# Fourteen products of zeros on TensorE ahead of its first real product, in an eight-core audio tower kernel

## The chip, the cores and the metric

The kernel runs on the eight cores of one Trainium2 chip, each of which works on one sample of the batch of eight; the cores exchange nothing. The metric is device time in microseconds of the slowest core, as a median over several executions. A core has five engines that run their own instruction streams and meet at semaphores: TensorE (PE), VectorE (DVE), ScalarE (ACT), GpSimd (POOL) and SyncE (SP), the last of which here only issues DMA transfers.

## The reference, cut to what matters

Each sample is an array of 128 channels by 750 time steps. The tower adds five stages into one residual stream `h` of 750 x 256:

```python
h = _L0_tok_ref(x, W, b)                       # smoothing along time, both ways, then a projection to 256
h = h + _L0_attn_ref(_layernorm(h), ...)       # causal attention, 16 heads
h = h + _L0_ffn_ref(_layernorm(h), ...)        # 8 experts, the best one per row
h = h + _L1_attn_ref(_layernorm(h), ...)       # causal attention with rotary positions
h = h + _L1_ffn_ref(_layernorm(h), ...)        # a product in 8-bit steps
```

The change lies ahead of the first stage, which is

```python
def step(carry, xi):
    carry = ALPHA * xi + (1.0 - ALPHA) * carry
    return (carry, carry)
fwd = _ewma_scan(xt)
bwd = _ewma_scan(xt[::-1])[::-1]
ewma = jnp.moveaxis((fwd + bwd) * 0.5, 0, 1)
return jnp.einsum('btc,dc->btd', ewma, W) + b
```

## The kernel before, in words

The 750 rows are cut into six blocks of 125 (`TB`), and these into three parts of two blocks (`NP`, `BP`). The order of all steps on every engine is laid down ahead of time by a planner; each engine walks its own list (`walk`) and waits at semaphores. PSUM has five banks for the general products (`bank0` to `bank4`), two score banks (`st[0]`, `st[1]`), which the attention scores use in turn and which nothing touches before the attention, and one bank `acc` for the sums over values.

What happens in the first 17 us, with the lines of the listing:

- SP issues the loads (`load`, L786 to L791): the sample `x` into `parts`, the projection's weights into `w_first`, the bias `b_tok`, the weights `w_qvk` and the last piece of the mask `causal`.
- POOL sets constants (L1349 to L1363), casts `w_first`'s identity part into `identb` (L1366), and then waits for `causal` and casts it into `maskb` (L1370). Only behind that, in its own order, stand the small steps of the first norm: `veps` (L1386) and `rstd` (L1390).
- ACT fills three rows of `kp` with ones (L1182), and has nothing else to do until the first transposed block.
- DVE sets `acc` to zero (L1434), waits for the sample, makes two end values (L1440, L1441) and the two scans along time, forward (L1444) and backward (L1445), into `hidden`.
- PE waits for the forward scan and the weights and begins the step `tok` (L860 to L870): for each part, two products with the forward scan and two with the backward scan add up in one bank. A product in 32-bit floats is two instructions in the trace, so the 12 products are 24 rows of L869: eight for a part, and of the first eight the last four also wait for the backward scan.
- DVE adds the bias and writes the residual `res` (L1474), takes the statistics of the norm (L1486, L1490), and, when POOL has made `rstd`, writes the normed rows of the first part into `xn` (L1498). The tensor `xn` is not written by anything before this.
- PE transposes `xn` (L849), ACT copies the result into `xt` (L1187), PE multiplies it by `w_qvk` (L1132), and the attention begins.

The lists of DVE and POOL begin with a function `load` that is called ahead of `walk`; PE has none before the change.

Of the kernel before, what the change touches and what calls it, by code (L numbers as in the profile page):

```python
# [19 lines left out]
BF16 = mybir.dt.bfloat16  # L20
# [7 lines left out]
TB = 125  # L28
# [7 lines left out]
ALPHA = 0.1  # L36
EPS = 1e-5
MAGIC = 1.5 * 2.0 ** 23
INT8_MAX = 127.0
NEG = -1e30  # L40
TWO_ONES = 1.0 + 2.0 ** -9 - 2.0 ** -16
# [40 lines left out]
SBANKS = 2  # L82
# [187 lines left out]
def blocks_of(p):  # L270
    return range(BP * p, BP * (p + 1))
# [279 lines left out]
def tower(nc, x, first, b_tok_in, wqvk_in, causal_in, misc_in, wo0_in, w1_in, w2_in, wqkv_in, wo1_in, rhs_in, out):  # L551
    ctx = ExitStack()
    with ctx:
        def sb(name, shape, dt=F32):
            return ctx.enter_context(nc.sbuf_tensor(name, shape, dt))

        def sem(name):
            return ctx.enter_context(nc.semaphore(name))
# [53 lines left out]
        xn = sb("xn", [TB, NT, D])  # L612
# [41 lines left out]
        st = [ctx.enter_context(nc.psum_tensor(f"st{i}", [128, 512], F32)) for i in range(SBANKS)]  # L654
# [11 lines left out]
        s_b2 = sem("b2_split")  # L666
        s_scaled = sem("w1_scaled")
        s_zeroed = sem("sums_zeroed")
        s_ends = sem("ends_set")
        s_scan = sem("scanned")  # L670
        s_stats = [sem(f"norm{n}_stats") for n in range(5)]
# [67 lines left out]
        def filled(ins, s):  # L739
            ins.then_inc(full[PLACES[s][0]], 1)  # L740
# [12 lines left out]
        def walk(engine, doing):  # L753

            for s in ORDER[engine]:
                doing[s[0]](s, *s[1:])
# [8 lines left out]
        def qb(p):  # L765

            return xn[:, BP * p, :].bitcast(BF16).rearrange("p (t d) -> p t d", t=BP)

        def q_last(t):

            return xn[:, t, 0:D // 2].bitcast(BF16)
# [69 lines left out]
        def _(pe):  # L841
            mm = nc.tensor.matmul
# [317 lines left out]
            def shiftpe(s, layer, r, half):  # L1160
# [4 lines left out]
                for k in range(GH * BP):  # L1165
# [2 lines left out]
                                               identb[0:TB, 0:TB])  # L1168
                filled(last, s)

            walk("PE", {"pack1": pack1, "qk0": qk0, "pack": pack, "shiftpe": shiftpe, "aofirst": aofirst, "wofirst": wofirst, "turnlast": turnlast, "aolast": aolast, "wolast": wolast,
                  "qtlast": qtlast, "ffnlast": ffnlast, "tok": tok, "xt": xt_, "qk": qk, "v": v, "bias1": bias1, "max": max_, "shift": shift, "scores": scores,
                  "values": values, "turn": turn, "ao": ao_, "wo": wo, "logit": logit, "mask": mask, "w1": w1, "w2": w2,
# [256 lines left out]
        def _(dve):  # L1430
            v = nc.vector

            def load():
                v.memset(acc[:], 0.0).then_inc(s_zeroed, 1)  # L1434

            def scan(s):
# [30 lines left out]
            def part(buffer, p):  # L1467
                return buffer[:, BP * p:BP * (p + 1), :]
# [59 lines left out]
            def max_(s, layer, r, u):  # L1528
                i, h, nh, k0, n = UNITS[r][u]
                _, h0, _ = ROUNDS[r]  # L1530
                slot = (layer * NR + r) % 2
                o = await_full(dve, s)
                to = mx[:, slot, h - h0:h - h0 + nh, i % BP] if i < SPLIT else mx2[:, h - h0, i % BP, min(k0, 1):min(k0, 1) + 1]
                if nh == 1 and k0 + n == (i + 1) * TB:

                    if layer == 0:
                        dve.wait_ge(s_load["causal"], 16)
                        dve.wait_ge(s_zeros, 1)
                    ins = v.tensor_tensor_reduce(o[0:TB, 0:n], o[0:TB, 0:n], causal[:, SPLIT * TB - n:SPLIT * TB], 1.0,  # L1539
                                                 NEG, ALU.add, ALU.max, to)  # L1540
                else:
                    ins = v.tensor_reduce(to, o[0:TB, 0:nh * n].rearrange("p (h t) -> p h t", h=nh), AX.X, ALU.max)  # L1542
                consumed(ins, s)
                if u == len(UNITS[r]) - 1:
                    split_maxima(s, layer, r)
# [80 lines left out]
            def rhs(s):  # L1626
# [5 lines left out]
                dve.wait_ge(s_rhs, 1)  # L1632
                v.tensor_scalar(r_abs[:, 1, :], r_abs[:, 0, :], 1e-12, 1.0 / INT8_MAX, ALU.max, ALU.mult).then_inc(s_rhs, 1)
                dve.wait_ge(s_rhs, 2)
                v.reciprocal(r_abs[:, 2, :], r_abs[:, 1, :]).then_inc(s_rhs, 1)
                dve.wait_ge(s_rhs, 3)
                for c in range(KC):
                    v.tensor_scalar(rhs_t[:, c, :], rhs_t[:, c, :], r_abs[:, 2, c:c + 1], INT8_MAX, ALU.mult, ALU.min)
                    last = v.tensor_scalar(r_diag[:, c, :], identf, r_abs[:, 1, c:c + 1], None, ALU.mult)
                last.then_inc(s_rhs, 1)  # L1640
                dve.wait_ge(s_rhs, 4)
                v.tensor_scalar(rhs_t[:], rhs_t[:], -INT8_MAX, MAGIC, ALU.max, ALU.add).then_inc(s_rhs, 1)
                dve.wait_ge(s_rhs, 5)
                v.tensor_scalar(rq_t, rhs_t[:], MAGIC, None, ALU.subtract).then_inc(s_rhs, 1)

            def quant(s, p):
# [3 lines left out]
                dve.wait_ge(s_amax, 3 * p + 1)  # L1650
                v.tensor_scalar(am[:, 1, at], am[:, 0, at], 1e-12, 1.0 / INT8_MAX, ALU.max, ALU.mult).then_inc(s_amax, 1)
                dve.wait_ge(s_amax, 3 * p + 2)
                v.reciprocal(am[:, 2, at], am[:, 1, at]).then_inc(s_amax, 1)
                dve.wait_ge(s_amax, 3 * p + 3)
                for t in blocks_of(p):
                    last = v.tensor_scalar(xh[:, t, :], xn[:, t, :], am[:, 2, t:t + 1], INT8_MAX, ALU.mult, ALU.min)
                last.then_inc(s_quant, 1)
                dve.wait_ge(s_quant, 3 * p + 1)
                v.tensor_scalar(part(xh, p), part(xh, p), -INT8_MAX, MAGIC, ALU.max, ALU.add).then_inc(s_quant, 1)
                dve.wait_ge(s_quant, 3 * p + 2)  # L1660
                v.tensor_scalar(qb(p), part(xh, p), MAGIC, None, ALU.subtract).then_inc(s_quant, 1)

# [10 lines left out]
            def store(s, p):  # L1673
                await_done(dve, ("ffn", p))
                v.tensor_tensor(part(res, p), part(res, p), part(xh, p), ALU.add).then_inc(s_out, 1)  # L1675

            load()
            def step(ins, t):
                ins.then_inc(s_tail[t], 1)
# [23 lines left out]
            def quantlast(s, t):  # L1703
# [8 lines left out]
                dve.wait_ge(s_tail[t], TAIL_SCALED)  # L1712
                step(v.tensor_scalar(xh[:, t, :], xh[:, t, :], -INT8_MAX, MAGIC, ALU.max, ALU.add), t)  # L1713
                dve.wait_ge(s_tail[t], TAIL_ROUNDED)
                step(v.tensor_scalar(q_last(t), xh[:, t, :], MAGIC, None, ALU.subtract), t)

# [124 lines left out]
```

## Time and profile before

| | |
|---|---|
| time, median of 3 executions | 304.77 us (304.16, 304.77, 313.1) |
| the profiled execution's own time | 302.74 us |
| its span on the slowest core (core 6) | 301.0 us |
| spans of the eight cores | 297.0 to 301.0 us |
| instructions on the slowest core | 6560 |
| TensorE products of the program in that span | 2420 rows |

A span runs from a core's first to its last instruction; the profiled time is 1.7 us longer than the longest span. Rows of the trace give the start and the duration of an instruction, the engine, the line, what is written and read, how many instructions a row joins (x), and in brackets how long the engine sat idle before it and whose work ended that. Products follow each other in a pipeline, so one lasts longer than the distance to the next; the pace is read from first and last starts. PEclk is the clock that the throttle granted, 1.00 being 2.4 GHz and 0.50 being 1.2 GHz.

### The profile page before, as it was taken

Reading aid. Unit: us, or ns where it says so; the run is one execution under the profiler, and the core shown is the slowest. Engines: PE = TensorE matmul, PEld = TensorE weight load, DVE = VectorE, ACT = ScalarE, POOL = GpSimd, SP = SyncE. Lnnn points to the kernel's source line nnn. Section 1 sums busy time; section 2 is a strip of 40 time slices with the busy share of each in tenths; the row PEclk is TensorE's granted clock in tenths of the full one; section 3 lists DMA queues with packets and bytes.
Section 4 is the critical chain, followed back from the end, with each engine's and each line's share of the span. In section 5 each row is a group of like instructions: output and inputs, shape, how many; then the busy total and the mean of one; then the engine's idle time right before and its main releaser. Section 6 shows DMA issues by size and latency. Waiting matters only on the chain. (4 is left out here: it accounts for less than half of the span.)

```text
span 301.0 us, 6560 instructions; the slowest of 8 cores (297.0 to 301.0 us)
## 1 busy us (share of the span) xinstructions
PE 266.6 (89%) x2420; PEld 184.1 (61%) x2420; DVE 226.3 (75%) x685; ACT 191.0 (63%) x329; POOL 68.4 (23%) x127
## 2 busy tenths in 40 slices
PE   0968999999999999999978999799899999999932
PEld 0737986576656675666746598765666765675410
DVE  4658778987879999600688599759994998995684
ACT  8677567577757645868065383583877778884611
POOL 9360003314111122500155100222021212120220
PEclk9999999999999999999998799989999999999975
DMA  7300696793000000000000004700253000000011
GB/s 103 105 0 0 141 216 124 146 299 118 2 3 1 2 2 2 4 0 2 0 0 1 0 2 113 177 21 0 83 151 80 0 2 3 0 18 20 1 34 37
DMA packets 10737, 15.15 MB, mean 50 GB/s; under 512 B 1378, under 2 KB 8528, under 8 KB 10704
## 3 DMA queue, kind: packets, MB, share of 16 engines
q1 hardware_dynamic: 10596, 14.69, 19.7%
q8 instruction: 20, 0.33, 0.5%
q14 instruction: 13, 0.11, 0.1%
q10 hardware_dynamic: 108, 0.02, 0.0%
HBM read 10.84 MB, written 3.84 MB: 49 GB/s over the span
## 5 line engine op out<-in xcount | busy, mean ns | idle before, releaser
L1240 ACT ACTIVATE probs<-st 125x500 f32<-125x500 f32 x168 | 91.2, 586 | 36.5 <-PE st L962 33.3
L1539 DVE CUSTOM_DVE_ANT_0 bank<-bank,causal 125x500 f32<-125x500 f32 (+1 forms) x128 | 76.6, 628 | 8.7 <-PE bank L931 8.1
L931 PE MATMUL bank<-kp,qp 96*125 96x250 bf16 (+1 forms) x384 | 68.5, 268 | 1.2 <-ACT qp L1187 0.3
L962 PE MATMUL st<-qp,kp 99*125 99x250 bf16 (+1 forms) x384 | 60.2, 265 | 3.0 <-ACT probs L1240 2.3
L1405 POOL TENSOR_SCALAR_AFFINE_SELECT probs<-probs 125x500 f32<-125x500 f32 x48 | 30.8, 645 | 132.2 <-ACT probs L1240 132.2
L931 PEld LDWEIGHTS bank<-kp,qp 96*125 96x125 bf16 x384 | 42.7, 136 | 24.7 <-issue 11.2
L980 PE MATMUL acc<-probs,va 125*17 125x250 f32 (+1 forms) x768 | 53.1, 355 | 0.1
L962 PEld LDWEIGHTS st<-qp,kp 99*125 99x125 bf16 x384 | 39.2, 137 | 14.5 <-ACT probs L1240 11.4
L1542 DVE TENSOR_REDUCE mx<-bank 125x1 f32<-125x250 f32 (+2 forms) x88 | 41.6, 483 | 7.6 <-PE bank L935 3.8
L1187 ACT ACTIVATE qp<-bank 3x1000 bf16<-3x1000 bf16 (+1 forms) x28 | 27.4, 994 | 9.0 <-PE bank L1167 6.8
L1187 ACT ACTIVATE xt<-bank 128x500 f32<-128x500 f32 (+4 forms) x24 | 12.8, 533 | 24.3 <-PE bank L849 14.4
L1503 DVE TENSOR_TENSOR res<-bank,res 125x256 f32<-125x256 f32 x20 | 8.3, 418 | 24.5 <-PE bank L1042 16.4
L980 PEld LDWEIGHTS acc<-probs,va 125*17 125x17 f32 x768 | 14.0, 96 | 14.7 <-issue 10.1
L1386 POOL TENSOR_SCALAR veps<-mv 125x2 f32<-125x2 f32 x14 | 3.5, 251 | 71.6 <-DVE mv L1490 71.5
L1539 DVE DVE_READ_ACCUMULATOR2_ANT mx<- 125x1 f32 x128 | 18.0, 140 | 0.0
L1049 PE MATMUL bank<-w_qkv,xt 128*125 128x512 f32 x24 | 12.7, 679 | 2.1 <-ACT va L1187 2.0
L869 PE MATMUL bank<-w_first,hidden 128*125 128x256 f32 x24 | 7.1, 465 | 7.0 <-DVE hidden L1444 7.0
L1167 PE MATMUL bank<-identb,ms 125*3 125x125 bf16 x160 | 12.2, 227 | 0.8 <-ACT qp L1187 0.4
L1187 ACT ACTIVATE os<-acc 128x250 f32<-128x250 f32 x24 | 9.2, 383 | 5.3 <-PE acc L980 5.1
L857 PE MATMUL bank<-w_o,xt 128*125 128x256 f32 x40 | 11.4, 414 | 0.9 <-ACT xt L1187 0.9
L1030 PE MATMUL bank<-xt,w 128*128 128x250 f32 x48 | 12.0, 380 | 0.2 <-ACT hidden L1263 0.2
L1041 PE MATMUL bank<-w,hidden 128*125 128x256 f32 x48 | 11.4, 383 | 0.6 <-issue 0.6
(184 smaller groups left out, 394.6 us busy)
## 6 DMA issues: line engine op xcount, KB each, us to landing
spread<-parts SPq DMA_DIRECT2D x8, 375.0 KB, 4.6
qp<-spread SPq DMA_DIRECT2D x24, 125.0 KB, 3.1
kp<-spread SPq DMA_DIRECT2D x24, 125.0 KB, 3.9
w<-in_w SPq DMA_DIRECT2D x2, 512.0 KB, 7.8
w_qvk<-in_wqvk SPq DMA_DIRECT2D x1, 768.0 KB, 9.2
w_qkv<-in_wqkv SPq DMA_DIRECT2D x1, 768.0 KB, 10.6
w_o<-in_wo SPq DMA_DIRECT2D x2, 256.0 KB, 8.2
misc<-in_misc SPq DMA_DIRECT2D x1, 506.0 KB, 5.7
```

What stands on the lines that cost most here:

```text
L857: last = mm(o[0:TB, 0:D], xt[:, c, t * TB:(t + 1) * TB], weights[:, c], start=(c == 0), stop=(c == KC - 1))
L931: last = mm(o[0:TB, j * n + k:j * n + k + w], qp[0:KROWS, p, h0 + j, i % BP * TB:(i % BP + 1) * TB], kp[layer][0:KROWS, (k0 + k) // TP, h0 ...
L962: last = mm(st[n % SBANKS][0:TB, j * nq:(j + 1) * nq], kp[layer][:, kb // BP, h, kb % BP * TB:(kb % BP + 1) * TB], qp[:, p, h, TP - nq:TP] ...
L980: last = mm(acc[32 * j:32 * j + DH + 1, a % ABANKS, TP - nq:TP], va[layer][:, kb, g * GH + j, :], probs[:, n % RING, j * nq:(j + 1) * nq], ...
L1030: mm(to, w_1[:, k, m * 128:(m + 1) * 128], xt[:, k, tokens(p)], start=(k == 0), stop=False)
L1049: last = mm(o[0:TB, :], xt[:, c, t * TB:(t + 1) * TB], w_qkv[:, c, 0:2 * D], start=(c == 0), stop=(c == KC - 1))
L1167: last = nc.tensor.transpose(low_view(s)[KROWS:SROWS, k * 128:k * 128 + TB], ms[:, rr % 2, at:3 * n:n], identb[0:TB, 0:TB])
L1187: return nc.scalar.activation(o, i, ACT.Copy)
L1240: nc.scalar.activation(probs[:, chunk % RING, half * 500:(half + 1) * 500], st[n % SBANKS][0:TB, 0:500], ACT.Exp, scale=scale).then_inc(s_ ...
L1405: g.affine_select(out=o, in_=o, compare_op=ALU.is_ge, fill=0.0, base=0, pattern=[[0, GH], [1, TB]], channel_multiplier=-1).then_inc(s_mask ...
L1539: ins = v.tensor_tensor_reduce(o[0:TB, 0:n], o[0:TB, 0:n], causal[:, SPLIT * TB - n:SPLIT * TB], 1.0, NEG, ALU.add, ALU.max, to)
L1542: ins = v.tensor_reduce(to, o[0:TB, 0:nh * n].rearrange("p (h t) -> p h t", h=nh), AX.X, ALU.max)
```

## The change

Ahead of its list, PE waits for a new semaphore and issues fourteen products. Both operands are the first block of `xn`, read as 512 columns of bf16 on 125 partitions; the results go in turn into the two score banks and are not read by anything. DVE sets that block of `xn` to zero as its first instruction, ahead of the zeroing of `acc`, and raises the semaphore. Nothing else is added, removed or put in another order.

```diff
@@
+IDLE_PRODUCTS = 14
...
+        s_idle = sem("idle_operand_set")
...
+            idle = xn[:, 0, :].bitcast(BF16)
+            pe.wait_ge(s_idle, 1)
+            for i in range(IDLE_PRODUCTS):
+                mm(st[i % SBANKS][0:TB, :], idle[:, 0:TB], idle, start=True, stop=True, skip_group_check=True)
             walk("PE", {"pack1": pack1, "qk0": qk0, ...
...
             def load():
+                v.memset(xn[:, 0, :], 0.0).then_inc(s_idle, 1)
                 v.memset(acc[:], 0.0).then_inc(s_zeroed, 1)
```

PE's list at its start, before the change; `scanned` counts the scans that are done, and x counts products of the program, each two rows in the trace if its operands are 32-bit floats:

```order
L840 UNCONDITIONAL_BRANCH [waits barrier_Pool_Activation_PE_DVE_SP_release]
L869 MATMUL bank<-w_first,hidden 125x256 [waits scanned,loaded_first]
L869 MATMUL bank<-w_first,hidden 125x256
L869 MATMUL bank<-w_first,hidden 125x256 [waits scanned]
L869 MATMUL bank<-w_first,hidden 125x256 x5
L869 MATMUL bank<-w_first,hidden 125x256 [waits bank3_done]
```

And with the change, where L1176 is the line of the new products and L871 the old L869:

```order
L842 UNCONDITIONAL_BRANCH [waits barrier_Pool_Activation_PE_DVE_SP_release]
L1176 MATMUL st<-xn 125x512 [waits idle_operand_set]
L1176 MATMUL st<-xn 125x512 x13
L871 MATMUL bank<-w_first,hidden 125x256 [waits scanned,loaded_first]
L871 MATMUL bank<-w_first,hidden 125x256
L871 MATMUL bank<-w_first,hidden 125x256 [waits scanned]
```

The first real product now stands behind fourteen others on its engine, and these behind one wait for DVE. DVE's list at its start, before the change:

```order
L1429 UNCONDITIONAL_BRANCH [waits barrier_Pool_Activation_PE_DVE_SP_release]
L1434 MEMSET acc 128x512
L1440 TENSOR_SCALAR hidden<-parts_0 128x1 [waits constants_set,loaded_x]
L1441 TENSOR_SCALAR hidden<-parts_0 128x1
L1444 SCALAR_TENSOR_TENSOR hidden<-decay,hidden,parts_0 128x749 [waits ends_set]
```

And with the change:

```order
L1435 UNCONDITIONAL_BRANCH [waits barrier_Pool_Activation_PE_DVE_SP_release]
L1440 MEMSET xn 125x256
L1441 MEMSET acc 128x512
L1447 TENSOR_SCALAR hidden<-parts_0 128x1 [waits constants_set,loaded_x]
L1448 TENSOR_SCALAR hidden<-parts_0 128x1
L1451 SCALAR_TENSOR_TENSOR hidden<-decay,hidden,parts_0 128x749 [waits ends_set]
```

One memset stands ahead of the old one; the wait for the sample is third instead of second.

## Rows read from the trace of the kernel before

**Rows 1.** The page's head and its table of engines: busy us, share, instructions.

```profile
span 301.0 us, 6560 instructions; the slowest of 8 cores (297.0 to 301.0 us)
...
PE 266.6 (89%) x2420; PEld 184.1 (61%) x2420; DVE 226.3 (75%) x685; ACT 191.0 (63%) x329; POOL 68.4 (23%) x127
```

**Rows 2.** Timeline of core 6, first 15 us, all engines: start, duration, instruction, idle before.

```profile
0.98 0.48 DVE L1434 MEMSET acc<- 128x512 f32 x1 [0.98 <-POOL neghalf L1350]
...
2.10 10.20 ACT L1182 ACTIVATE kp<-decay 3x12000 bf16<-3x12000 f32 x1
...
4.78 0.15 DVE L1440 TENSOR_SCALAR hidden<-parts 128x1 f32<-128x1 f32 x1 [3.32 <-DMA parts<-in_x]
...
5.03 1.78 DVE L1444 TENSOR_TENSOR_SCAN hidden<-decay,hidden,parts 128x749 f32<-128x749 f32 x1
6.73 1.76 DVE L1445 TENSOR_TENSOR_SCAN hidden<-decay,hidden,parts 128x749 f32<-128x749 f32 x1
...
6.96 7.12 PE L869 MATMUL bank<-w_first,hidden 128*125 128x256 f32 x24 [6.96 <-DVE hidden L1444]
...
10.66 0.69 DVE L1474 SCALAR_TENSOR_TENSOR res<-bank,b_tok 125x512 f32<-125x512 f32 x1 [2.17 <-PE bank L869]
...
11.90 0.29 POOL L1370 CAST maskb<-causal 125x125 bf16<-125x125 f32 x1 [3.33 <-DMA causal<-in_causal]
...
12.51 0.23 POOL L1386 TENSOR_SCALAR veps<-mv 125x2 f32<-125x2 f32 x1 [0.31 <-DVE mv L1490]
12.82 0.72 POOL L1390 TENSOR_TENSOR rstd<-veps,neghalf 125x2 f32<-125x2 f32 x1
...
14.06 0.70 DVE L1498 TENSOR_SCALAR xn<-res,mv,rstd 125x256 f32<-125x256 f32 x2
...
14.82 0.65 PE L849 MATMUL bank<-w_first,xn 125*128 125x125 f32 x4 [0.75 <-DVE xn L1498]
```

**Rows 3.** Line 869 alone, core 6, ahead of 10.4 us: durations min/median/max, first and last start.

```profile
L869 PE MATMUL bank<-w_first,hidden x8: 547/631/758, 7.0 to 10.1; 128*125 128x256 f32 x8
```

**Rows 4.** The same line on core 6 from 10.9 us on.

```profile
L869 PE MATMUL bank<-w_first,hidden x15: 379/379/380, 10.7 to 13.7; 128*125 128x256 f32 x15
```

**Rows 5.** The same line on core 4 ahead of 12.0 us.

```profile
L869 PE MATMUL bank<-w_first,hidden x13: 634/634/762, 6.4 to 11.7; 128*125 128x256 f32 x13
```

**Rows 6.** Stretches of core 6: engines' busy time, then PEclk, DMA share, GB/s.

```profile
7.00:14.10 7.10, 7.07 (x24) 5.47 (x24) 4.79 (x12) 5.29 (x1) 2.68 (x5) 1.00 0.40 116
14.10:16.20 2.10, 0.66 (x5) 0.46 (x5) 2.03 (x7) 0.67 (x2) 1.46 (x4) 1.00 0.00 0
...
157.00:160.60 3.60, 3.19 (x7) 2.24 (x8) 2.93 (x6) 3.42 (x5) 2.03 (x3) 0.53 0.00 0
```

**Rows 7.** Spans and mean granted clock by core, five of the eight.

```profile
core 0: 298.3 us, clock 0.984
core 1: 300.2 us, clock 0.987
...
core 5: 297.4 us, clock 0.983
core 6: 301.0 us, clock 0.965
core 7: 297.7 us, clock 0.984
```

**Rows 8.** Timeline of DVE on core 0, between 12 and 16 us.

```profile
13.12 0.69 DVE L1474 SCALAR_TENSOR_TENSOR res<-bank,b_tok 125x512 f32<-125x512 f32 x1 [0.81 <-PE bank L869]
...
14.79 0.70 DVE L1498 TENSOR_SCALAR xn<-res,mv,rstd 125x256 f32<-125x256 f32 x2
```

**Rows 9.** The same on core 1: its backward scan, first bias add, and norm.

```profile
7.17 1.75 DVE L1445 TENSOR_TENSOR_SCAN hidden<-decay,hidden,parts 128x749 f32<-128x749 f32 x1
11.19 0.69 DVE L1474 SCALAR_TENSOR_TENSOR res<-bank,b_tok 125x512 f32<-125x512 f32 x1 [2.26 <-PE bank L869]
...
15.46 0.71 DVE L1498 TENSOR_SCALAR xn<-res,mv,rstd 125x256 f32<-125x256 f32 x2
```

**Rows 10.** The same on core 5, the norm alone.

```profile
13.92 0.70 DVE L1498 TENSOR_SCALAR xn<-res,mv,rstd 125x256 f32<-125x256 f32 x2
```

**Rows 11.** Timeline of PE on core 6 in a dense stretch of bf16 products.

```profile
32.79 0.27 PE L931 MATMUL bank<-kp,qp 96*125 96x250 bf16 x1
32.90 0.22 PE L935 MATMUL bank<-maskb,identb 125*125 125x125 bf16 x1
```

## The prediction

> **What bounds the kernel now.** I read the page's head first: PE is busy 89% of the span, and no other engine comes near [rows 1], so over most of the 301.0 us anything that delays PE's work delays the end. The change touches only the first 15 us, so the timeline of that stretch came next. There PE is not yet the whole story; there is one chain through all engines [rows 2]: the sample lands and DVE starts at 4.78, the forward scan ends at 6.81, PE starts at 6.96, DVE can add the bias at 10.66, POOL has `rstd` at 13.54, DVE writes `xn` from 14.06, PE transposes it at 14.82. Between 8.49 (end of the backward scan) and 10.66 DVE waits 2.17 us for PE alone.
>
> Next I looked at the pace of those first PE products, line 869 by itself. The first eight on core 6 start between 7.0 and 10.1, seven steps in 3.1 us, 0.44 us each [rows 3]. The later fifteen start between 10.7 and 13.7, fourteen steps in 3.0 us, 0.21 us each, for the same shape [rows 4]. That is a factor of two, the factor between 1.2 and 2.4 GHz. The PEclk column shows 1.00 for this stretch [rows 6], so the column does not tell of the slow start, and the distance of the starts has to. On core 6 the pace doubles some 3.5 us after PE's first product; on core 4 the thirteenth product, which starts 5.3 us after the first, is still slow by its duration of 634 ns against 379 [rows 4, 5]. In both cases PE had worked without a pause from its first product on.
>
> Last, does a late start come out at the end of the span? I take a core's span less the start of its first `xn` write. Core 0: 298.3 - 14.79 = 283.5. Core 1: 300.2 - 15.46 = 284.7. Core 5: 297.4 - 13.92 = 283.5 [rows 7 to 10]. The starts differ by 1.5 us, the rests by 1.2 us at most and by 0.0 between cores 0 and 5. A microsecond at the start is therefore worth about a microsecond at the end. Core 6 has 301.0 - 14.06 = 286.9, 3.4 us more than cores 0 and 5: it is the only one of the five with a mean clock as low as 0.965, and one of its stretches at the lower clock, at 157 us, has PEclk 0.53 [rows 2, 6, 7]. This has nothing to do with the change and is a matter of which core is hit.
>
> **The change part by part.**
>
> *The zeroing of `xn`.* The nearest row is the zeroing of 512 columns of `acc`, 0.48 us [rows 2]; half the columns make 0.25 us. It could be as short as 0.1 us, or as long as 0.5. It starts at 0.98 in place of `acc`. DVE then sits idle 3.32 us until the sample lands [rows 2], and this wait hides both memsets; nothing else is queued that minds. Cost on the path: 0. If the cover were gone it would be 0.25 us.
>
> *The fourteen products.* They begin at 0.98 + 0.25 + a hand-over; PE's start at 6.96 behind the scan's end at 6.81 gives 0.15 for that [rows 2], so at about 1.4 us. The trace before has no 512-column bf16 product. In the dense stretch 250 columns take 0.11 us from start to start [rows 11], so 512 take 0.23 at full clock and 0.45 at half. All fourteen at full clock would take 3.2 us and end at 4.6; all at half 6.3, ending at 7.7. I take between: slow for 3.5 us, as on core 6 (eight products), then six at 0.23, ending at 6.3; or slow for something over 5.3 us, as on core 4, ending about 7.2. The next product in PE's order is the first of line 869, which waits for the scan until 6.96. So the burst is hidden, or overruns by up to 0.7 us in the worst case. Such an overrun has cover of its own: at full pace the four forward products of part 0 take 4 x 0.21 = 0.86 us, end at 7.8, and the next four cannot start before 8.49 + 0.15 = 8.64. That is 0.8 us of slack. Cost: 0.
>
> *What it brings.* If the clock is up when line 869 begins, the backward four of part 0 run from 8.64 to 9.50, and DVE can add the bias some 0.2 us later, at 9.70 (before, the eighth started at 10.1, lasted to about 10.5 at the slow pace, and DVE began at 10.66). That is 10.66 - 9.70 = 0.96 us on core 6. What is late next is POOL: its `maskb` cast waits for a DMA until 11.90 and ends at 12.19, and `veps` stands behind it [rows 2]. `veps` would have been possible at 12.51 - 0.96 = 11.55, so POOL now gains 0.3 us only; `rstd` is there at 13.23 instead of 13.54. But `rstd` was not what DVE waited for: DVE wrote `xn` at 14.06, 0.5 us after it, being busy with part 1. Now DVE would be free at 13.10 and waits until 13.28. The write of `xn` moves from 14.06 to 13.28: 0.78 us. ACT's fill of `kp` ends at 12.30 and stays clear of this [rows 2].
>
> On a core where the slow pace lasts longer there is a second term. On core 0 DVE waits another 0.81 us for the bank of part 1 [rows 8]; at the full pace that bank is ready at 9.5 + 8 x 0.21 = 11.2, before DVE asks for it. On core 1 the backward scan ends at 8.92, so the add can start at 8.92 + 0.15 + 0.86 + 0.2 = 10.13 instead of 11.19 [rows 9]: 1.06, and by core 0's row another 0.8, together 1.9 us.
>
> *Does the clock stay up?* Between burst and line 869 PE may idle up to 0.7 us, and between the forward and the backward four some 0.8. Before the change PE is busy for 0.66 of the 2.10 us from 14.10 to 16.20, and the granted clock there is 1.00 [rows 6]. I count no loss.
>
> *The sum.* For the profiled execution: core 6 goes from 301.0 to 300.2, core 1 from 300.2 to 298.3, the others stay below; 302.74 - 0.8 = 301.9. But that execution's longest core was the one with the stretches at the lower clock later on, and one whose pace at the start rose early, so that its gain is small. Where a core like 1 or 0 is the slowest, the gain is 1.9. I take 1.4, between 0.8 and 1.9. The median of the runs, 304.77, lies 2.0 above the profiled execution; the gain is a difference and I subtract it there: 304.77 - 1.4 = 303.4. The forecast's own bounds are 302.9 and 304.0, without the spread between executions, for which two of the runs, 304.16 and 304.77, show 0.6.
>
> **The rivals.**
>
> *A, slower: zeros don't raise the clock.* If products of zeros leave it at half, PE is held until 1.4 + 6.3 = 7.7 instead of 6.96, and line 869 then runs at the slow pace as before, with its rise to full clock no earlier. All eight products of part 0 move by 0.7 us, and so do the add and, by the rests above, the end: 304.77 + 0.7 = 305.5; on core 4, whose first product starts at 6.4 [rows 5], it would be 1.3, up to 306.1. It decides as soon as the burst, at half clock, ends behind the scan. For it: no row shows what PE's clock does on zeros. Against: the rise in rows 3 to 5 follows on unbroken work, and I see no reason in the trace why the values should count. The Trainium skill (TensorE: Matmul & The Clock Gate, Part 1) says that the default state is throttled and that activity lifts it, which fits the pace in rows 3 and 4; but it also says that another limiter, one on current, depends on the data and isn't set off by operands that are all zero. A gate that went by data in that way would give this rival's time; a gate that goes by work gives the forecast's. Chance 0.12.
>
> *B, the gain is absorbed.* POOL's `maskb` is bound to a DMA landing at 11.90, which the change does not move. If DVE had to wait for `rstd` in full, only 0.3 us would be left, 304.5. Against: DVE has other work then, as counted. Chance 0.12.
>
> *C, it doesn't do what it says.* The burst ends at 4.6 to 6.3 and the clock has fallen, or not risen, when line 869 begins, without PE being held: no change, 304.8. Against: the gap is under 1 us if the products are slow at first. Chance 0.08.
>
> **How the numbers follow.** The forecast has 0.68. The range takes in the forecast's bounds, B and C, and A's lower price, widened below for executions in which a core like 1 sets the time and for the spread of 0.6: 301.9 to 305.5. A measurement of this kernel can tell about 2% from no change, 6.1 us; no case comes near that on either side. Faster by over 2%: 0.01; within: 0.98; slower: 0.01.
>
> **What would show it.** Right: the rows of line 869 (then 871) are all at 0.21 us from start to start on every core, the bias add starts some 1 us earlier against the end of the scans, DVE's wait for part 1's bank is gone, and span less `xn` start stays at 283 to 285 on cores without stretches at the lower clock. The fourteen products begin at about 1.4 us, the first ones 0.45 us apart, the last ones 0.23. Wrong: line 869 begins at 0.43 us pace behind the burst (A), or later than 0.15 us behind the scan without slack to cover it, or `xn` moves by 0.3 us or less (B), or the rests grow by what the starts gain.

## The result and the profile after

The changed kernel takes 302.77 us (median of 16 executions) against 304.75 us for the kernel before, measured beside it: a ratio of 0.9913, 95% interval 0.9885 to 0.9941. Executions in which a whole die ran slower are left out of every ratio and every mean span, on both sides, which is why the ratio is not the quotient of the medians. On another chip the same pair gave 0.9905 (0.9874 to 0.9937). The forecast was 303.4 us, in a range of 301.9 to 305.5. The kernel is faster, by more than forecast, but the profile shows that the number came together from three terms (the start, the clock behind it, the end of the span), of which the prediction had counted one.

The head of the page after and its table of engines, to set beside [rows 1]:

```profile
span 301.2 us, 6589 instructions; the slowest of 8 cores (295.6 to 301.2 us)
...
PE 270.8 (90%) x2434; PEld 186.1 (62%) x2434; DVE 226.9 (75%) x686; ACT 191.0 (63%) x329; POOL 68.3 (23%) x127
```

The longest span of this one execution is no shorter than before (301.0), so a look at the slowest core alone would have said that nothing was gained. The mean over the eight cores is 298.3 against 298.6 in the two profiled executions; over the executions timed on that other chip it is 296.87 against 298.73. "Mean span" below is this: the mean over all cores and executions, always beside the kernel before on the same chip.

The start as planned, on core 1 of the changed kernel, where the forward scan ends at 6.81 as on core 6 before (timeline, all engines, to set beside [rows 2]):

```profile
0.92 0.27 DVE L1440 MEMSET xn<- 125x256 f32 x1 [0.92 <-PEq L1842]
...
1.25 6.03 PE L1176 MATMUL st<-xn 125*125 125x512 bf16 x14 [1.25 <-DVE xn L1440]
...
5.03 1.78 DVE L1451 TENSOR_TENSOR_SCAN hidden<-decay,hidden,parts 128x749 f32<-128x749 f32 x1
6.72 1.75 DVE L1452 TENSOR_TENSOR_SCAN hidden<-decay,hidden,parts 128x749 f32<-128x749 f32 x1
7.11 1.03 PE L871 MATMUL bank<-w_first,hidden 128*125 128x256 f32 x4
...
8.53 4.58 PE L871 MATMUL bank<-w_first,hidden 128*125 128x256 f32 x20 [0.39 <-DVE hidden L1452]
9.70 0.69 DVE L1481 SCALAR_TENSOR_TENSOR res<-bank,b_tok 125x512 f32<-125x512 f32 x1 [1.22 <-PE bank L871]
...
11.73 0.29 POOL L1376 CAST maskb<-causal 125x125 bf16<-125x125 f32 x1 [3.17 <-DMA causal<-in_causal]
12.07 0.23 POOL L1392 TENSOR_SCALAR veps<-mv 125x2 f32<-125x2 f32 x1
...
13.15 0.73 DVE L1505 TENSOR_SCALAR xn<-res,mv,rstd 125x256 f32<-125x256 f32 x2
```

The lines on the burst and on the first real products, same core (durations min/median/max, first and last start):

```profile
L1176 PE MATMUL st<-xn x14: 431/634/687, 1.2 to 6.8; 125*125 125x512 bf16 x14
...
L871 PE MATMUL bank<-w_first,hidden x24: 377/379/481, 7.1 to 12.7; 128*125 128x256 f32 x24
```

All fourteen start some 0.43 us apart here, so the clock rises only at the end of the burst; cores 3 and 4 are alike, and on the other five the distance falls to 0.22 us after eight to eleven steps. Line 871 then has the durations of [rows 4] on every core, 379 or 380 ns in the median and 481 at most; none has the 631 of [rows 3]. The add stands 1.22 us behind the backward scan instead of 2.2, and `xn` is written at 13.15 instead of 14.06. On the eight cores `xn` is written 5.06 us behind the backward scan in the mean; before it was 6.27. DVE's wait for the bank of part 1, 0.32 to 1.11 us on six cores before, is gone on all eight.

What went wrong is seen on core 2, the slowest. Its timeline, DVE and PE:

```profile
9.63 0.69 DVE L1481 SCALAR_TENSOR_TENSOR res<-bank,b_tok 125x512 f32<-125x512 f32 x1 [2.07 <-DMA b_tok<-in_b_tok]
...
13.49 0.73 DVE L1505 TENSOR_SCALAR xn<-res,mv,rstd 125x256 f32<-125x256 f32 x2 [0.46 <-POOL rstd L1396]
...
14.29 0.65 PE L851 MATMUL bank<-w_first,xn 125*128 125x125 f32 x4 [1.92 <-DVE xn L1505]
```

Two stretches of core 2 (busy time of PE, PEld, DVE, ACT, POOL, then PEclk, DMA share, GB/s):

```profile
12.00:15.50 3.50, 1.01 (x6) 0.41 (x4) 2.97 (x9) 0.81 (x2) 2.65 (x7) 1.00 0.00 0
15.50:18.90 3.40, 3.24 (x4) 1.50 (x5) 1.10 (x5) 1.15 (x3) 0.93 (x2) 0.50 0.00 0
```

And the projections behind them, line 1134, on core 2 and on core 1:

```profile
L1134 PE MATMUL bank<-w_qvk,xt x8: 592/742/1188, 15.7 to 20.4; 128*125 128x512 f32 x8
...
L1134 PE MATMUL bank<-w_qvk,xt x8: 592/592/665, 15.3 to 18.4; 128*125 128x512 f32 x8
```

Against the backward scan PE is done with line 871 some 1.8 us earlier than on this core before, but `xn` comes only 0.6 us earlier (5.94 us behind the scan, before 6.56), held up on this core by the bias' DMA and then by POOL. PE works for 1.01 us of 3.50, and the granted clock falls to 0.50 for the next 3.4 us. The eight products of line 1134 take 4.7 us from the first to the last start instead of 3.1: 1.6 us, more than the start had gained. In this execution it happened on cores 0, 2 and 6, and on cores 5 and 7 some 7 us later; before, no core has a stretch below 1.00 up to 27 us.

Last, the end of the span, in a place that the change does not touch. What SP waits for, on core 0 before and on core 1 after (us in total, times, longest):

```profile
SPq L553 <- DMA out<-res: 2.1, 1, 2.1
```

```profile
SPq L554 <- DMA out<-res: 1.2, 1, 1.2
```

From DVE's last instruction to the end of the span it is 3.01 to 3.57 us on the eight cores before, and 2.35 to 2.62 after. The DMA queues in that last stretch, core 0 before and core 1 after (packets, MB, share):

```profile
q1 hardware_dynamic: 154, 0.13, 14.4%
q14 instruction: 1, 0.01, 0.6%
```

```profile
q1 hardware_dynamic: 182, 0.14, 22.1%
```

Before, one 8 KB packet of instructions is loaded while the last store is under way; after, there is none there. It is so on all eight cores: before, this load starts 1.2 to 1.6 us behind DVE's last instruction and SP waits 1.8 or 2.1 us; after, it starts 3.35 to 3.7 us ahead of it and SP waits 1.2.

### The profile page after: what moved, and what is told of

Read it like the earlier page. It is cut to its first block and busy times, and to the rows that moved or that the text cites. A ratio compares the mean times of both kernels' runs of the same rounds, so it can differ in the third digit from the quotient of the medians.

```text
span 301.2 us, 6589 instructions; the slowest of 8 cores (295.6 to 301.2 us)
## 1 busy us (share of the span) xinstructions
PE 270.8 (90%) x2434; PEld 186.1 (62%) x2434; DVE 226.9 (75%) x686; ACT 191.0 (63%) x329; POOL 68.3 (23%) x127
## 5 line engine op out<-in xcount | busy, mean ns | idle before, releaser
L933 PEld LDWEIGHTS bank<-kp,qp 96*125 96x125 bf16 x384 | 43.3, 137 | 25.9 <-issue 10.9
L859 PE MATMUL bank<-w_o,xt 128*125 128x256 f32 x40 | 12.1, 436 | 0.9 <-ACT xt L1193 0.9
L1051 PE MATMUL bank<-w_qkv,xt 128*125 128x512 f32 x24 | 11.0, 601 | 1.4 <-ACT va L1193 1.4
L1169 PE MATMUL bank<-identb,ms 125*3 125x125 bf16 x160 | 11.4, 218 | 0.8 <-ACT qp L1193 0.4
L1169 PEld LDWEIGHTS bank<-identb,ms 125*3 125x3 bf16 x160 | 8.8, 86 | 3.7 <-issue 2.0
```

Of the source, the lines that this page charges most:

```text
L859: last = mm(o[0:TB, 0:D], xt[:, c, t * TB:(t + 1) * TB], weights[:, c], start=(c == 0), stop=(c == KC - 1))
L933: last = mm(o[0:TB, j * n + k:j * n + k + w], qp[0:KROWS, p, h0 + j, i % BP * TB:(i % BP + 1) * TB], kp[layer][0:KROWS, (k0 + k) // TP, h0 ...
L1169: last = nc.tensor.transpose(low_view(s)[KROWS:SROWS, k * 128:k * 128 + TB], ms[:, rr % 2, at:3 * n:n], identb[0:TB, 0:TB])
```

## The experiments

The first four ran on one chip, the next four on a second, the last three on a third. Theory: the burst lifts the clock ahead of line 871; the rest of the difference was to be found. Each expectation is quoted as it was before the run.

**One product instead of fourteen.**

```diff
-IDLE_PRODUCTS = 14
+IDLE_PRODUCTS = 1
```

> One product of zeros instead of fourteen; the memset, the wait and the order stay. Theory (the burst's work raises the clock before line 871 begins): the products of line 871 start at 0.43 us from each other again for 3.5 to 6 us, the bias add stands 2.2 us behind the end of the backward scan as before the change, no core has a stretch at PEclk 0.5 between 14 and 26 us, and the time is that of the kernel before within 0.3%. Rival (the memset's place or the wait alone moves the start): the add stands 1.2 us behind the scan as with fourteen, and the time is 0.9% below before.

Measured: 0.9945 (0.9917 to 0.9973), mean span 0.89 us below before. The products of line 871 are slow again (core 5, the line by itself):

```profile
L871 PE MATMUL bank<-w_first,hidden x24: 379/536/762, 5.9 to 13.6; 128*125 128x256 f32 x24
```

The add stands 2.20 us behind the scan, as before the change: theory right, rival wrong. But the time is not that of before, and one core has a stretch at the lower clock at 16 us. So something else in the change gains 0.9 us with the start unchanged, which neither theory nor rival had. All eight spans end 2.3 to 2.5 us behind DVE's last instruction. This is the run that found the term at the end.

**Twenty-eight products.**

```diff
-IDLE_PRODUCTS = 14
+IDLE_PRODUCTS = 28
```

> Twenty-eight products of zeros. Theory: ten to thirteen at 0.43 us, the rest at 0.215, so the burst ends at 9 to 10.2 us, some 2.5 us behind the forward scan; line 871 then runs all eight products of part 0 at once in 1.72 us, and the add comes at 10.9 to 12, 1.5 to 2.3 us later than with fourteen, 0.3 to 1.3 later than before the change. Part 1 follows without a wait. Time 0.2 to 0.6% above the kernel with fourteen, near before. Rival (a longer burst is free since PE waits anyway): as with fourteen.

Measured: 1.0004 (0.9973 to 1.0034). The last product of the burst on core 1 starts at 10.0, and the add waits for PE:

```profile
L1176 PE MATMUL st<-xn x28: 379/447/687, 1.2 to 10.0; 125*125 125x512 bf16 x28
...
12.15 0.69 DVE L1481 SCALAR_TENSOR_TENSOR res<-bank,b_tok 125x512 f32<-125x512 f32 x1 [4.43 <-PE bank L871]
```

The add stands 3.69 us behind the scan in the mean, 2.3 more than with fourteen. The time is the one expected against before, but 0.9% above the kernel with fourteen rather than 0.2 to 0.6%. The length of the burst is a choice between two costs, and the longer one gives everything back, also the gain at the end of the span, which is still there (2.35 to 2.5 us behind DVE's last instruction).

**Fills in the early waits.** A helper issues products of zeros ahead of a step; the zeros, also those of the burst, now have a tile of their own, which DVE sets:

```diff
+FILL = {("xt", 0, 0): 3, ("qk0", 0): 3, ("xt", 0, 1): 2, ("qk", 0, 0, 1): 4, ("pack", 0, 0): 4}
...
+                if engine == "PE":
+                    doing["idle"](FILL.get(s, 0))
                 doing[s[0]](s, *s[1:])
```

> The burst of fourteen stays (its zeros now in a tile of their own), and two to four products of zeros are put into each of five later waits of PE up to 26 us: ahead of the first transposes, the first projections, the second transposes, the part-1 projections and the first packing. Theory (with the burst PE ends its first products earlier, its waits up to 26 us are then thin enough that the clock falls on some cores, and one such stretch costs 1.7 us): no core shows PEclk 0.5 between 8 and 27 us, lines after keep the full pace, and the time is 0.2 to 0.5% below the kernel with fourteen. Rival (those stretches have nothing to do with PE's work): cores with PEclk 0.5 at 14 to 26 us remain, and the fills only delay, 0 to 0.3% above the kernel with fourteen.

Measured: 0.9923 (0.9893 to 0.9953), mean span 1.80 us below before. Core 0 of the changed kernel and core 0 of this one, 8 to 27 us:

```profile
8.00:27.00 19.00, 14.72 (x52) 9.33 (x52) 11.25 (x27) 12.20 (x15) 7.81 (x15) 0.91 0.13 41
```

```profile
8.00:27.00 19.00, 17.23 (x84) 11.31 (x83) 12.82 (x29) 12.97 (x16) 7.64 (x15) 1.00 0.10 36
```

PEclk is 1.00 there on all eight cores, against five at 0.91 in the changed kernel: the fall follows PE's thin work, and the rival is wrong. All profiles bear it out: 16 of the 40 cores in the five with a burst and no fills have such a stretch that begins before 25 us, and none of the 32 in the four with both. The gain in time did not come: the mean span is not below the changed kernel's (1.86 below before). The traces show nine stretches of 3.4 us at PEclk 0.5 between 150 and 280 us on the eight cores, against nine in the profiled execution of the changed kernel and four before.

**The mask ahead of w_qvk.**

```diff
-                                       ("wqvk", w_qvk[:].rearrange("p c n -> p (c n)"), wqvk_in),
-                                       ("causal", causal[:, (SPLIT - 1) * TB:SPLIT * TB], causal_in[:, T - TB:T])):
+                                       ("causal", causal[:, (SPLIT - 1) * TB:SPLIT * TB], causal_in[:, T - TB:T]),
+                                       ("wqvk", w_qvk[:].rearrange("p c n -> p (c n)"), wqvk_in)):
```

> The burst of fourteen, and the mask's 61 KB are loaded ahead of the 768 KB of w_qvk instead of behind. Theory (on cores where the mask lands at 11.5 us or later POOL's cast of it holds up rstd, and with it DVE's write of xn): the cast runs right behind the one of identb at about 8.6 us on every core, xn is written 4.6 to 4.9 us behind the end of the backward scan on all cores that do not wait for b_tok, against 5.4 to 5.9 on the late ones with fourteen; PE's wait ahead of the first transposes is shorter there, so fewer cores fall to PEclk 0.5 at 14 to 16 us. Time 0.1 to 0.4% below the kernel with fourteen. Rival (POOL's wait has cover): no change in xn's place, and w_qvk's later landing costs 0 to 0.2%.

Measured: 0.9923 (0.9895 to 0.9951), mean span 1.88 us below before. On core 0:

```profile
6.80 1.75 DVE L1452 TENSOR_TENSOR_SCAN hidden<-decay,hidden,parts 128x749 f32<-128x749 f32 x1
...
8.59 0.29 POOL L1376 CAST maskb<-causal 125x125 bf16<-125x125 f32 x1
...
13.18 0.70 DVE L1505 TENSOR_SCALAR xn<-res,mv,rstd 125x256 f32<-125x256 f32 x2
```

`xn` is written 4.62 us behind the scan on seven cores of eight, and none waits for POOL any more; in the changed kernel `xn` waited for `rstd` on cores 0, 2 and 6 and came 5.4 to 5.9 us behind the scan there. In the time it is not seen: the gain is no larger than the changed kernel's.

**The changed kernel again, beside two halves of it.**

> The changed kernel itself, fourteen products, beside the next three on one chip. The traces so far show three terms: the start (xn written 4.6 to 5.9 us behind the backward scan instead of 5.6 to 6.8), the wait for the last store at the end (2.4 us from DVE's last instruction to the end of the span instead of 3.0 to 3.6), and more stretches at PEclk 0.5. Theory with all three: mean span of a core 0.9 us (end) + 1.3 (start) - 0.6 (clock) = 1.6 us below before, time 0.5 to 0.9% below before. Rival (the start alone): 0.3 to 0.5% below.

Measured: 0.9905, mean span 1.86 us below before, a little beyond the theory and far from the rival. Next, the same burst, but POOL sets the zeros, so that DVE's list is as long as before the change:

```diff
+                g.memset(xn[:, 0, :], 0.0).then_inc(s_idle, 1)
                 g.memset(decay[:], 1.0 - ALPHA).then_inc(s_const, 1)
...
-                v.memset(xn[:, 0, :], 0.0).then_inc(s_idle, 1)
```

> The burst of fourteen as it is, but POOL zeroes xn, so DVE's list has as many instructions as before the change. Theory (the extra DVE instruction moves the loading of an 8 KB piece of instructions off the end of the span, where it held up the last packet of the last store): the start is that of the changed kernel, the 8 KB load stands behind DVE's last instruction again, the tail is 3.0 to 3.6 us, and the mean span of a core is 0.8 us above the changed kernel's. Rival (the tail is shorter because of PE's products or by chance of the chip): tail 2.4 us, time as the changed kernel's.

Measured: 0.9993 (0.9957 to 1.0029), mean span 0.81 us below before. The start is the changed kernel's (`xn` 4.89 us behind the scan), and the end is that of before: SP's wait and the 8 KB load in the last stretch are back (core 0):

```profile
SPq L554 <- DMA out<-res: 2.1, 1, 2.1
...
q14 instruction: 1, 0.01, 0.7%
```

The tail is 3.02 to 3.26 us on the eight cores. Then the other half alone, DVE's memset without a burst:

```diff
+                v.memset(xn[:, 0, :], 0.0)
                 v.memset(acc[:], 0.0).then_inc(s_zeroed, 1)
```

> The kernel before with one thing added: DVE zeroes xn's first block ahead of acc. No semaphore, no products of zeros. Theory (the instruction count of DVE sets the tail): start as before the change, bias add 2.2 us behind the backward scan; tail 2.4 us; mean span of a core 0.8 to 0.9 us below before, time 0.3 to 0.5% below. Rival: tail 3.0 to 3.6 us and the time of the kernel before.

Measured: 0.9961 (0.9924 to 0.9998), mean span 1.04 us below before; the start is that of before (2.21 us from scan to add), the tail 2.34 to 2.46 (core 0):

```profile
SPq L553 <- DMA out<-res: 1.2, 1, 1.2
```

The halves add up: 0.81 for the burst and 1.04 for one instruction more on DVE are 1.85, and the whole gives 1.86; each of the three is good to about 0.3 us, by the spread of its executions. Of the 1.04 the tail is 0.8 (2.40 against 3.21 us in the mean of the profiled cores); where the other 0.2 comes from is open.

**Fills in the later waits too**, with the early mask load:

```diff
+FILL = {("xt", 0, 0): 3, ("qk0", 0): 3, ("xt", 0, 1): 2, ("qk", 0, 0, 1): 4, ("pack", 0, 0): 4,
+        ("xt", 3, 1): 5, ("wo", 0, 5): 4, ("v", 1, 0): 4, ("qktok", 2): 7, ("scores", 1, 0, 0, 1, 0): 6}
```

> The burst of fourteen, the mask's load ahead of w_qvk, the sixteen products of zeros in five waits up to 26 us, and twenty-six more in five waits of PE between 152 and 192 us (the second transposes of the third norm, a wo, the first v, the third qktok, and a score step whose fill goes to the bank acc). Theory (the burst takes away the tie between the kernel's start and the clock's rise, so that more cores meet the thin stretches at 152 to 170 and 188 to 194 us at a time when the clock falls, 1.7 us each): hardly a core shows PEclk 0.5 ahead of 280 us, mean clock 0.982 or more on most cores, and the time is 1.1 to 1.5% below before, the best so far. Rival (the fills delay the waiting steps behind them): PEclk as in theory, but spans as with the early fills, 0.7 to 0.8% below before.

Measured: 0.9844 (0.9795 to 0.9892), mean span 3.31 us below before. Spans and mean clock of its cores, to set beside [rows 7]:

```profile
core 0: 295.5 us, clock 0.988
core 1: 295.6 us, clock 0.984
core 2: 295.5 us, clock 0.989
core 3: 294.8 us, clock 0.986
core 4: 295.7 us, clock 0.987
core 5: 295.1 us, clock 0.989
core 6: 295.1 us, clock 0.989
core 7: 295.3 us, clock 0.986
```

PEclk is 1.00 from 8 to 280 us on every core, and the spans of this execution lie within 0.9 us, where they spread over 4.0 before. From the first normed write of `xn` to DVE's last instruction the eight cores take 279.9 to 280.6 us; in the changed kernel it is 280.0 on the core without a stretch at the lower clock and 283.1 to 285.4 on the five with two or three. That is theory against rival: the fills don't delay, and the stretches at the lower clock were what set the slowest core. It beats both kernels. A repeat on the third chip gave 0.9865 (0.9825 to 0.9905), mean span 3.48 below before. In its profile one core, 6, still falls to PEclk 0.5, at 47 us, and has a span of 298.2 against 294.9 to 295.7 on the others:

> The kernel with burst, fills and early mask load again, on the chip of the two others: mean span of a core 295.2 to 295.6 us, time 1.3 to 1.6% below before.

**The fills without the burst.**

```diff
-IDLE_PRODUCTS = 14
+IDLE_PRODUCTS = 0
```

> The kernel with fills in ten waits and the early mask load, but without the burst: no product of zeros ahead of line 871's successor, all forty-two later ones stay. Theory (burst and fills are terms of their own): the first products run at 0.43 us from start to start as before the change, xn is written 5.5 to 6.7 us behind the backward scan instead of 4.6 to 5, so the mean span of a core is 0.9 to 1.8 us above the kernel with burst and fills, and the time about 0.4% above it, 1.1% below before. Rival (the fills alone make the gain and the burst is worth nothing beside them): mean span within 0.3 us of the kernel with both.

Measured: 0.9916 (0.9882 to 0.995), mean span 1.97 us below before, 1.5 us above the kernel with both. Its core 0 starts slowly as of old: the first add waits for the eight products until 9.66, and the second part is waited for as in [rows 8]:

```profile
9.66 0.69 DVE L1488 SCALAR_TENSOR_TENSOR res<-bank,b_tok 125x512 f32<-125x512 f32 x1 [2.26 <-PE bank L876]
...
12.22 0.69 DVE L1488 SCALAR_TENSOR_TENSOR res<-bank,b_tok 125x512 f32<-125x512 f32 x1 [0.80 <-PE bank L876]
```

So with the clock kept up behind it the burst is worth 1.5 us, and without the fills 0.8. The fills did not keep it up everywhere: the slowest core, 1, is at PEclk 0.5 for 6.8 us from 198 us on.

**Fills at the end too.**

```diff
+        ("qtlast", 4): 9, ("ffnlast", 4): 2, ("qtlast", 5): 3, ("ffnlast", 5): 2}
```

> The same with sixteen more products of zeros in the four waits of PE behind 282 us, ahead of the last two blocks' transposes and products. If PE's clock at PEclk 0.5 there costs what the small products' doubled duration is, some 0.15 to 0.3 us are gained from the last DVE instruction of block 5; if the fills overrun the waits, as much is lost. Expected: within 0.1% of the kernel without them.

Measured: 0.9863 (0.9822 to 0.9904) beside 0.9865 without them, mean span 0.26 us longer. The last add of DVE shows why, first on core 3 without these fills, then with them on core 3, whose clock stays up, and on core 0, whose clock falls while they run:

```profile
291.61 0.48 DVE L1733 SCALAR_TENSOR_TENSOR xh<-bank,am,w_qvk 125x256 f32<-125x256 f32 x1 [0.85 <-PE bank L1131]
```

```profile
291.30 0.48 DVE L1734 SCALAR_TENSOR_TENSOR xh<-bank,am,w_qvk 125x256 f32<-125x256 f32 x1 [0.50 <-PE bank L1132]
```

```profile
291.25 0.48 DVE L1734 SCALAR_TENSOR_TENSOR xh<-bank,am,w_qvk 125x256 f32<-125x256 f32 x1 [1.31 <-PE bank L1132]
```

Both sides of the expectation came about. From DVE's last reduction over both blocks (L1664) to its last instruction every core takes 15.1 us without these fills. With them cores 1, 3 and 6 take 14.7, and the other five, which are at PEclk 0.5 for 3.4 us there, 15.3 to 15.5, as the slow fills overrun the waits. The two cancel.

## Why the prediction was right, and where it was not

The direction was right and the size within the range, but two of its steps missed, in opposite directions, and that the total came near by their meeting was luck.

- *What bounds the start: the slow first products.* Right. With one product they are slow again, with fourteen none of line 871 is.
- *The fourteen products are hidden.* Right on seven cores: they start at 1.25 and end between 6.1 and 7.5, against a forecast of 6.3 to 7.2. On core 4, where the scan ends early, line 871 begins 1.17 us behind it; the 0.8 us of slack covers all but 0.2 of that, and the add comes 1.43 us behind the scan. That there is a price behind this was right too, since twenty-eight cost it.
- *What it brings, 0.8 to 1.9 us by core.* Right: `xn` moved by 1.2 us against the scan in the changed kernel's first profile, 1.3 in its second. On cores 0, 2 and 6 POOL was next late, as said; the bias' DMA, late on core 2 by 2.07 us of waiting, was not thought of.
- *"Cost: 0" for the zeroing of `xn`.* This step failed. I costed its duration (0.25 expected, 0.27 measured, hidden) and not its place in DVE's list. One instruction more moved the loading of an 8 KB piece of instructions out of the last store's way. By itself it is worth 1.04 us of mean span, 0.8 of it at the end, about as much as the burst.
- *"I count no loss" for the clock.* This step failed. I read from [rows 6] that PE at 0.66 of 2.10 us keeps its clock, but took that gap as it was before; the change itself widened it, because PE's part moved by 2 us and DVE's by 1. The sign of being wrong that the prediction had named came about in the first profile: the span less the start of the normed write of `xn` grew from 284.2 to 285.1 us in the mean of the cores, although the end had become 0.8 shorter. With POOL's zeroing, where that end is as before, the start gains 1.4 us and the mean span 0.81; the missing 0.6 is put down to the stretches at the lower clock, early and late, and not measured by itself.
- *The sum.* 1.4 us forecast. The start less what the clock takes back is 0.8, the instruction on DVE 1.0: 1.9 in the mean span, 2.0 between the medians.
- *Rival A* is out: behind products whose operands are all zero, line 871 runs at 379 ns instead of 631. The Trainium skill's data-dependent limiter (TensorE: Matmul & The Clock Gate, Part 1) is not this gate; with the sentence there that activity lifts the throttle the trace agrees: line 1176 takes 634 ns early and 431 at the end. *Rival B* holds in part on three cores (`xn` waits for `rstd` for 0.46 us on cores 0 and 2, 0.93 on core 6), and *rival C* on none.

Two links are argued and not shown. That the load on queue 14 delays the end of the store rests on their standing in the same stretch, and on SP's wait growing from 1.2 to 1.8 or 2.1 us whenever it is there. It is not the data that come later: on core 1 the store's last packet ends 1.71 us behind DVE's last instruction in both kernels, but the last of its semaphore increments lands at 2.63 before and 2.04 after, and the one ahead of that at 2.11 and 2.03. The Trainium skill (DMA: Bandwidth & Descriptors, Queues, rings and completion order) says that a semaphore's increment lands only after every earlier write of its DMA engine, across queues. That would be the mechanism, and a single late increment agrees with it; no run shows that it belongs to the DMA engine of the load. And what decides how many stretches at the lower clock a kernel meets between 150 and 195 us is open: below a mean clock of 0.974 were 28% of the cores' runs of the changed kernel and 33% with POOL's zeroing, but 22% before, against 6% with one product, 5% with the memset alone and none with all fills.

## What to carry to other kernels

An early burst that lifts TensorE's clock is worth what the first real products lose at half clock, but only if it ends before they are wanted and if PE's waits behind it don't let the clock fall; a few products in those waits are what made it pay in full. Where a kernel's time is that of the slowest of eight cores, look at all of them: one stretch at half clock on one core hides a gain on eight. And when a change adds an instruction, run that instruction alone as well: its place in an instruction list can weigh more than what it does.

## What the runs showed of the hardware that was not expected

- One DVE instruction more or less shifted an 8 KB instruction load against the end of the kernel, and the span by 0.8 us (tail 3.2 against 2.4 us). The Trainium skill (Runtime: NRT & Kernel Launch, Instruction fetch mechanics) calls the cost of going from one block of instructions to the next mostly hidden. Here the measurement differs, by these 0.8 us, for a load that stands in the last store.
- PEclk reads 1.00 ahead of the first rise of the clock although products run at half pace ([rows 3, 6]); the distance between starts is what tells.
- Products of zeros between 8 and 280 us cost nothing that can be seen, although PE was already the busiest engine: with 42 of them in ten waits, and the early mask load, the mean span is 1.45 us below the changed kernel's on the same chip.
- Sixteen more at the end shortened the last stage by 0.35 us on the cores whose clock stayed up and lengthened it by 0.24 to 0.45 on those where it fell.
